# A GRU with a routed feed-forward layer: x loaded in transfers of 32 rows, biases first on their queue, warming matmuls split up

### What does this kernel compute?

```python
def cell(h, x):                      # 32 steps, one after another; h is [32, 256]
    gi = x @ W_ih + b_ih
    gh = h @ W_hh + b_hh
    i_r, i_z, i_n = jnp.split(gi, 3, axis=-1)
    h_r, h_z, h_n = jnp.split(gh, 3, axis=-1)
    r = jax.nn.sigmoid(i_r + h_r)
    z = jax.nn.sigmoid(i_z + h_z)
    n = jnp.tanh(i_n + r * h_n)
    h_new = (1.0 - z) * n + z * h
    return (h_new, h_new)
...
probs = jax.nn.softmax(xt @ w_router, axis=-1)       # xt: the 1024 hidden states
topk_p, topk_idx = jax.lax.top_k(probs, TOPK)
basis = jax.nn.silu(xt @ w_gate) * (xt @ w_up)       # 8 bases of 128
mixed = jnp.einsum('tek,tki->tei', mix[topk_idx], basis)
out = ... mixed @ w_down, weighted, plus a shared expert
return x + out
```

### What was edited?

Each load of x is now one transfer for each step within a chunk (32 partitions, all chunks of the group at once): four transfers for chunks 0 and 1 on ScalarE's queue, four for chunks 2 to 7 on SyncE's. One semaphore stands for chunks 0 and 1, and one for the others. The biases are issued ahead of x. The 28 warming matmuls become 13 at the start and 2 between the turning of x and `x_part(0)`; they write another bank. One early x part instead of two runs ahead of the first `h_part`; the second moves to the filler of step 0.

```diff
-WARM = 28
+WARM = 13
 EARLY = [4, 5, 6, 8, 12, 13, 16, 20, 24, 28]
-BEFORE_FIRST = 2
-EARLY_AFTER = [1, 2, 2, 3]
+BEFORE_FIRST = 1
+EARLY_AFTER = [2, 2, 2, 3]
...
-        ld_xtok = [sem(f"ld_xtok{c}") for c in range(NC)]
+        ld_xfirst = sem("ld_xfirst")
+        ld_xrest = sem("ld_xrest")
...
-        def load_x(queue, c):
-            queue.dma_start(xtok[:, c, :], x.rearrange("b (c t) d -> c t b d", t=TC)[c]).then_inc(ld_xtok[c], 16)
+        def load_x(queue, c0, c1, loaded):
+            for t in range(TC):
+                queue.dma_start(xtok[Q * t:Q * (t + 1), c0:c1, :],
+                                x.rearrange("b (c t) d -> t b c d", t=TC)[t, :, c0:c1]).then_inc(loaded, 16)
...
-            for c in range(2, NC):
-                load_x(sp, c)
+            load_x(sp, 2, NC, ld_xrest)
...
-            load_x(act, 0)
             for name, dst in ((b_ih, bi4), (b_hh, bh4)):
                 act.dma_start(dst[:, :, :], name.rearrange("(g j c) -> j g c", g=3, j=NJ)).then_inc(ld_bias, 16)
-            load_x(act, 1)
+            load_x(act, 0, 2, ld_xfirst)
             act.dma_start(h0[:, :], cond.rearrange("b (j c) -> j b c", j=NJ)).then_inc(ld_h0, 16)
...
             def turn_x(c, dst, half):
-                pe.wait_ge(ld_xtok[c], 16)
+                pe.wait_ge(ld_xfirst if c < 2 else ld_xrest, 16 * TC)
...
+            def keep_warm(count):
+                for _ in range(count):
+                    pe.matmul(turned[:, 0:2 * P], empty[:, 0:P], empty[:, :], start=True, stop=True)
+
             pe.wait_ge(empty_ready, 1)
-            for _ in range(WARM):
-                pe.matmul(route[:, 0:2 * P], empty[:, 0:P], empty[:, :], start=True, stop=True)
+            keep_warm(WARM)
...
             turn_x(0, route, 0)
             turn_x(1, unit_bank[2], 0)
+            keep_warm(2)
             x_part(0)
...
             def residual(p, source):
                 dve.wait_ge(down_ready, p + 1)
-                dve.wait_ge(ld_xtok[p], 16)
+                dve.wait_ge(ld_xfirst if p < 2 else ld_xrest, 16 * TC)
```

### What does the profiler show before the change?

One profiled execution on the slowest core, in us unless ns is written; L12 is line 12 of the kernel. 1 busy time (PEld: TensorE's weight loads), 2 busy tenths in 40 slices (PEclk: granted clock), 3 DMA queues, 4 the chain that ended last, 5 costly groups with the idle time before them and its releaser, 6 DMA issues.

```text
span 153.0 us, 4034 instructions
## 1 busy us (share of the span) xinstructions
PE 139.2 (91%) x1491; PEld 99.8 (65%) x1491; DVE 110.1 (72%) x412; ACT 68.8 (45%) x224; POOL 60.8 (40%) x114
## 2 busy tenths in 40 slices
PE   7689898698579999999999999999999999998970
PEld 5445576465457678667776777677767776886860
DVE  1012566799968977898789778868877897798850
ACT  0310437665576455345434543455255535433820
POOL 1010020418544971493258134714561465166110
PEclk9965999999999999999999999999999999999998
DMA  5824997100000000000010001000100010000101
GB/s 137 290 95 127 266 340 237 40 2 0 0 4 2 0 4 0 17 20 6 0 39 0 0 0 39 2 0 6 34 0 4 0 34 6 0 0 0 39 9 59
DMA packets 5639, 7.12 MB, mean 47 GB/s; under 512 B 756, under 2 KB 4084, under 8 KB 5620
## 3 DMA queue, kind: packets, MB, share of 16 engines
q1 hardware_dynamic: 5192, 6.56, 14.0%
q10 hardware_dynamic: 428, 0.30, 0.6%
HBM read 5.81 MB, written 1.05 MB: 45 GB/s over the span
## 4 chain that ended last, share of the span: by engine, by line
PE 68%; DVE 17%; DMA 4%; ACT 3%; issue 2%; POOL 1%; ACTq 1%; DVEq 0%
PE unit L588 28%; PE gates L579 13%; PE gates L549 9%; PE down L653 5%; DMA bh<-in_L_cond_b_hh_dram 4%; DVE sc_out L819 2%; DVE wlo L839 2%; PE unit L563 2%; DVE keys L902 2%; ACT sc_add L400 2%; PE route L600 1%; PE route L527 1%; DVE pre L810 1%; DVE p L867 1%; PE gates L520 1%
## 5 line engine op out<-in xcount | busy, mean ns | idle before, releaser
L588 PE MATMUL unit<-whi,hThi 128*128 128x512 f32 x80 | 33.7, 422 | 2.4 <-POOL wlo L325 2.4
L291 POOL CAST hThi<-hT 128x64 fp32r<-128x64 f32 x32 | 8.1, 252 | 67.5 <-DVE hT L826 65.2
L588 PE MATMUL unit<-wlo,hThi 128*128 128x512 f32 x80 | 31.6, 395 | 0.0
L588 PE MATMUL unit<-whi,hTlo 128*128 128x512 f32 x80 | 31.6, 395 | 0.0
L393 ACT ACTIVATE trz<-gates 128x128 f32<-128x128 f32 x32 | 8.9, 277 | 49.7 <-PE gates L579 49.7
L579 PE MATMUL gates<-whh,hT 128*32 128x192 f32 x512 | 27.4, 332 | 3.1 <-DVE hT L826 3.0
L579 PEld LDWEIGHTS gates<-whh,hT 128*32 128x32 f32 x512 | 13.4, 109 | 13.7 <-issue 5.9
L819 DVE TENSOR_TENSOR_SCAN sc_out<-sc_mul,sc_add 128x128 f32<-128x128 f32 x32 | 15.0, 469 | 8.2 <-ACT sc_add L400 8.0
L588 PEld LDWEIGHTS unit<-whi,hThi 128*128 128x128 f32 x80 | 15.1, 189 | 7.7 <-issue 2.8
L549 PE MATMUL gates<-wih,xT 128*32 128x192 f32 x352 | 19.5, 344 | 0.2 <-DVE xT L785 0.2
L588 PEld LDWEIGHTS unit<-whi,hTlo 128*128 128x128 f32 x80 | 15.0, 188 | 3.5
(11 more groups left out here) (126 smaller groups left out, 235.4 us busy)
## 6 DMA issues: line engine op xcount, KB each, us to landing
wraw<-in_L_ffn_w_gate_dram SPq DMA_DIRECT2D x2, 512.0 KB, 6.5
wraw<-in_L_ffn_w_up_dram SPq DMA_DIRECT2D x2, 512.0 KB, 9.6
out_dram<-ot SPq DMA_DIRECT2D x8, 128.0 KB
wih<-in_L_cond_W_ih_dram SPq DMA_DIRECT2D x2, 384.0 KB, 4.4
xtok<-in_x_dram SPq DMA_DIRECT2D x6, 128.0 KB
whh<-in_L_cond_W_hh_dram SPq DMA_DIRECT2D x2, 256.0 KB, 6.2
xtok<-in_x_dram ACTq DMA_DIRECT2D x2, 128.0 KB
whh<-in_L_cond_W_hh_dram SPq DMA_DIRECT2D x2, 128.0 KB, 4.9
```

The costliest lines, as they stand in the source:

```text
L588: last = pe.matmul(dst, st[:, p % 2, s, :, :].rearrange("p t b -> p (t b)"), w[:, s, :, cols], start=(s == 0 and n == 0), stop=(s == KB - ...
```

### How fast was the old version?

| what | value |
|---|---|
| time, median of 3 runs | 154.78 us (154.21 to 155.02) |
| the profiled execution: its time, its span | 154.82 us, 153.0 us |
| TensorE (PE) busy | 139.2 us, 91% of the span |
| VectorE (DVE) busy | 110.1 us, 72% |
| ScalarE (ACT) busy | 68.8 us, 45% |
| GpSimd (POOL) busy | 60.8 us, 40% |
| mean granted TensorE clock | 0.974 |
| chain that ended last: PE, DVE, DMA | 68%, 17%, 4% |

### What was predicted before the run?

The prediction took one chain in the first 17 us, headed by the late second bias transfer, as the bound. Its terms, 2.8 + 0.7 - 0.2 = 3.3 us saved, gave 151.4 us, range 149.9 to 153.4.

### What happened to the run time?

The kernel now needs 1.4% less time.

| what | before | after |
|---|---|---|
| time, median | 154.67 us (154.21 to 155.02, 4 runs) | 152.69 us (152.01 to 153.12, 4 runs) |
| ratio | | 0.986, 95% interval 0.983 to 0.989 |
| measured again, beside other kernels | 154.85 us (17 runs) | 152.25 us (6 runs), ratio 0.982, interval 0.979 to 0.986 |
| the profiled execution: its time, its span | 154.82, 153.0 us | 153.11, 150.4 us |
| TensorE busy | 139.2 us (91%) | 136.9 us (91%) |

The kernel became 2.0 us faster in the first measurement and 2.6 in the second. The spans differ by 2.6 us. Two of the first four executions spent 2.7 and 3.0 us outside the span, where the others spent 1.8 and 1.9, as before; that is why the first median shows less.

A forecast was written before the change was run, and what follows sets the result against it.

The forecast's parts named there:

- The biases were to come near 4.9 us, 2.8 earlier: Start of the kernel: issued ahead of x, the bias transfer starts near 0.75 us instead of 1.94; saves 2.8 us.
- The first 256 KB of x had to be there by about 8 us: Start: condition for the bias gain; transfers of 32 rows should use all engines, and 306 GB/s should suffice.
- One early x part (x times W_ih for a later step) leaves the stretch: 0.7 us: Ahead of the first h part: half of 1.53 us moves into step 0's 0.75 us TensorE wait; saves 0.7 us.
- The half clock likely stays for the first x parts, as before: First x parts: the half clock of 9.3 us likely stays, at 2.79 us for 32 matmuls.
- 0.2 was forecast: Behind the turning of x: two warming matmuls mostly fill a wait for the copy of x, costing perhaps 0.2 us.
- A microsecond saved ahead of the first h part was to be one at the end: From the first h part at 16.53 us, TensorE and the recurrence are busy almost without pause, so savings carry through.
- The way to the other side that was named: First steps: TensorE waits for x, stays at half clock, all gain returned, ending near 155.7 us; slower given 0.06.

### Why the prediction came true, and where its sum was off

It forecast 151.4 us (149.9 to 153.4), a gain of 3.3 us from the stretch ahead of the first h part, of which each microsecond would reach the end. The time fell from 154.67 to 152.69 us, and in a second measurement from 154.85 to 152.25. Direction and main mechanism were right; the sum was 0.7 to 1.3 us too large, and its largest term came out by luck.

**Main cause.** The turning of the first x starts 2.83 us earlier, at 8.06 instead of 10.89 us. TensorE needs two loads for it, the biases (spread first) and x, and the change brings both forward together. With the biases put back behind x the kernel took 154.74 us (ratio 0.998), because the biases came at 7.88 us again; with x back in transfers of 128 rows, four steps outermost, it took 155.38 us (1.004), because the two chunks landed at 9.0 and 11.8 us. Both loads changed and nothing else gave 152.92 us (0.988); everything else changed and the loads left gave 154.87 us (1.000).

**The biases were to come near 4.9 us, 2.8 earlier.** They came at 4.06 us, 3.6 earlier. The term 2.8 was still right in size, by two errors that cancel, which is luck: the biases came sooner and were spread at the full pace (1.5 us instead of 2.7), and then TensorE waited 1.87 us for x.

**The first 256 KB of x had to be there by about 8 us, and at 306 GB/s should be.** It was, at 8.0 us, and that was no longer early enough. The prediction treated x as a condition to be met. It had become what ends last. The gain of the start is set by it, and moving the first x ahead of W_ih, with chunks 2 and 3 apart from the later ones, took off a further 1.9 us (150.36 us, beside 152.25 for the changed kernel).

**One early x part (x times W_ih for a later step) leaves the stretch: 0.7 us.** Right by the traces. With that part put back, turning to first tanh takes 7.23 us instead of 6.60, and step 0 takes the part at no cost (2.92 us to the next tanh, 2.93 before). The medians (152.5 us with it put back) are too scattered to show it.

**The half clock likely stays for the first x parts, as before.** This is where the sum was mis-sized. The half clock (granted 0.50; an x-part matmul takes 527 ns instead of 326) stayed for them (2.72 us against 2.79), but it also covered the early x part (1.28 us for 16 matmuls; both of the kernel before took 1.53 us) and the first h part (1.02 us instead of 0.70). The work moved 2.8 us forward and the return of the full clock only 1.2, from 15.3 to 14.1 us. Turning to first tanh therefore took 6.60 us, against 6.36 before, in spite of the part that left: the turning with the two warming matmuls 0.24 more (0.2 was forecast), x parts 0.07 less, early parts 0.25 less, h part 0.32 more. So 2.83 - 0.24 = 2.59 us, where the prediction had 2.8 + 0.7 - 0.2 = 3.3: the 0.7 us of the part that left went to the half clock.

**A microsecond saved ahead of the first h part was to be one at the end.** Exactly so: the first tanh and that of the last step are both 2.59 us earlier, and the span 2.6.

**The way to the other side that was named** (TensorE waits for x and stays at half clock through the first steps) happened in part: the wait was 1.87 us and the half clock lasted to 14.1 us, into the first h part. In the trace it took back 0.7 of the 3.3 us, not all. The split warming had a share in that: with all 28 at the start, the clock was back at 12.1 us and the kernel took 151.81 us, though that interval overlaps with that of the changed kernel. What keeps the clock low is not settled. It does not take the wait for x: with the first x ahead of W_ih and chunks 2 and 3 apart, TensorE had no wait from 1.05 us on, and the 32 matmuls of the first x parts took 2.79 us all the same.

What stays open: how much of the gain the moved early part and the split warming carry together. By the medians they gain 0.2 to 0.7 us (152.92 us without both, 152.25 and 152.69 with), by the traces, one execution each, they cost 0.73 us between the start of the turning and the tanh of step 1. Open is also why x lands at 8.0 us in one profiled execution and at up to 8.6 in others with the same loads.

### What carries over to other kernels?

When the first work needs several loads, a change to one of them can be worth nothing until the next to land is early too: list when each lands, and after a change look again at which ends last (here biases, then x, then the initial state and the later chunks). A queue's order is the lever, and what is needed first should stand in front, in transfers that use all engines, and with a semaphore for no more than the first consumer needs. Warming matmuls were worth most here where real work followed them without a wait: with x late, 28 at the start instead of 13 and 2 took off 0.4 to 0.9 us by the medians (151.81 us), with intervals that overlap; with x early, 7 more at the start and 2 more behind the turning took 2 us off (150.36 to 148.35).

### What did the runs show of the hardware?

- A transfer with four steps outermost keeps 0.27 of the transfer engines busy at 94 GB/s. The Trainium skill, "DMA: Bandwidth & Descriptors", section "Why a DMA increments its semaphore by 16 and not by 1", says that the number of engines is the largest up to 16 that divides the slowest dimension of both sides; the trace agrees (four of sixteen).
- Transfers of 32 rows use all engines, but not at their full rate. While mostly the later chunks of x load in the changed kernel the engines move 198 GB/s at a share of 1.16 (8.5 to 12.5 us), and 386 GB/s at 1.05 while the weights of the feed-forward layer load to 128 partitions (14 to 18 us):

```profile
8.50:12.50 4.00, 4.00 (x46) 2.42 (x48) 0.76 (x2) 0.00 (x0) 0.00 (x0) 0.50 1.16 198
14.00:18.00 4.00, 3.90 (x83) 2.77 (x79) 2.06 (x10) 2.17 (x7) 0.56 (x2) 0.98 1.05 386
```

  The Trainium skill, "SBUF — State Buffer", section "Door 1: The DMA port swizzle", says that partitions 0 to 31 reach 8 of the 16 ports; half the rate agrees with that, but no run here took the row count alone apart. The size of the pieces alone does not explain it: they are 1 KB in both forms of x, and in the old form the four engines moved about 23 GB/s each (an estimate, 94 / 4), as with the weights (386 / 16 = 24), against 12 with 32 rows (198 / 16).
- A small transfer can hold back a large one behind it on the same queue: the initial state (32 KB in pieces of 256 bytes) ahead of x delayed the landing of x by more than 3 us, to 11.5 us, and the kernel took 154.64 us.
- The granted clock that is printed can miss the low level. In the kernel with x back in transfers of 128 rows it reads 1.00 throughout the start, while the 32 matmuls of the first x parts take 527 ns each, as at a printed 0.50; at the full pace they take 326 ns. The duration of a known matmul is the safer reading.
- Behind the same 13 warming matmuls the spreading of the biases ran at the full pace in one profile of the changed kernel (1.07 us for 16 matmuls) and at half pace in the other (1.96 us).
